# A transformer layer on eight cores: V products between score units, a bank of their own for each half, and half of Wo ahead of the last V product

**Profile.** The page is one execution under the profiler, slowest core; times in us unless marked ns, Lnnn a source line. Parts: engine busy times, 40 slices in busy tenths (PEclk is TensorE's granted clock), DMA queues, the critical chain, the costliest instruction groups (busy, mean ns, idle before and its releaser), DMA issues.

```text
span 94.2 us, 1535 instructions; the slowest of 8 cores (93.1 to 94.2 us)
## 1 busy us (share of the span) xinstructions
PE 82.0 (87%) x555; PEld 62.9 (67%) x556; DVE 70.0 (74%) x173; ACT 49.7 (53%) x90; POOL 29.6 (31%) x43
## 2 busy tenths in 40 slices
PE   4997999997899999999997978997999999997200
PEld 1343999997687687772562556634999999996100
DVE  4639856889567986969999904899979999370880
ACT  5013551169958599994699573973902222271310
POOL 7920197327062849693792000000000000000000
PEclk9999999999999999999999999999999999999985
DMA  2989999899999999981000000000000000000003
GB/s 29 197 208 352 317 314 303 282 374 322 342 335 348 322 359 354 316 275 51 0 0 7 0 0 0 0 0 0 0 0 0 7 0 0 0 0 0 0 3 111
DMA packets 2599, 13.02 MB, mean 138 GB/s; under 512 B 288, under 2 KB 800, under 8 KB 1696
## 3 DMA queue, kind: packets, MB, share of 16 engines
q1 hardware_dynamic: 2448, 12.80, 43.6%
q10 hardware_dynamic: 144, 0.13, 0.4%
HBM read 12.66 MB, written 0.26 MB: 137 GB/s over the span
## 4 chain that ended last, share of the span: by engine, by line
PE 55%; DMA 16%; DVE 9%; ACT 9%; SPq 4%; issue 3%; DVEq 0%; ACTq 0%
PE ps L946 16%; DMA gu_raw<-gu 16%; PE ps L830 7%; PE ps L851 6%; PE ps L959 6%; PE ps L865 5%; PE ps L734 3%; PE ps L887 2%; PE ps L832 2%; PE ps L906 2%; ACT kT L383 2%; PE ps L739 2%; ACT probs L439 2%; PE ps L854 2%; DVE stats L645 2%
## 5 line engine op out<-in xcount | busy, mean ns | idle before, releaser
L345 POOL TENSOR_TENSOR gul<-gu_raw,guh 128x256 fp32r<-128x256 f32 x24 | 19.8, 856 | 12.6 <-ACT guh L376 12.6
L439 ACT ACTIVATE probs<-ps 128x384 f32<-128x384 f32 (+1 forms) x24 | 11.8, 530 | 3.5 <-PE ps L854 3.4
L830 PE MATMUL ps<-kT,qT 128*128 128x256 f32 (+2 forms) x32 | 11.5, 407 | 0.3 <-ACT qT L390 0.3
L851 PE MATMUL ps<-qT,kT 128*128 128x256 f32 (+2 forms) x32 | 11.7, 411 | 0.0
L595 DVE TENSOR_REDUCE mx<-ps 128x1 f32<-128x512 f32 (+1 forms) x16 | 9.5, 619 | 2.9 <-PE ps L832 2.7
L782 PE MATMUL ps<-warm 128*128 128x512 bf16 x32 | 9.9, 466 | 1.4 <-POOL warm L313 1.3
L376 ACT ACTIVATE guh<-gu_raw 128x768 fp32r<-128x768 f32 x8 | 6.7, 843 | 2.8 <-DMA gu_raw<-gu 2.7
L851 PEld LDWEIGHTS ps<-qT,kT 128*128 128x128 f32 x32 | 6.3, 197 | 2.8 <-ACT probs L439 2.3
L782 PEld LDWEIGHTS ps<-warm 128*128 128x128 bf16 x33 | 3.7, 115 | 6.2 <-issue 3.0
L618 DVE TENSOR_TENSOR wdl<-wd_raw,wdh 128x1536 fp32r<-128x1536 f32 (+1 forms) x4 | 7.3, 1831 | 0.1
L854 PE MATMUL ps<-identb,maskb 128*128 128x128 bf16 x32 | 7.4, 230 | 0.0
(11 more groups left out here) (108 smaller groups left out, 185.0 us busy)
## 6 DMA issues: line engine op xcount, KB each, us to landing
gu_raw<-gu SPq DMA_DIRECT2D x2, 1536.0 KB, 16.6
wd_raw<-wd SPq DMA_DIRECT2D x1, 2816.0 KB, 16.6
gu_raw<-gu SPq DMA_DIRECT2D x1, 1408.0 KB, 25.0
x<-x SPq DMA_DIRECT2D x4, 256.0 KB, 5.7
wq<-wq SPq DMA_DIRECT2D x1, 1024.0 KB, 9.0
wo_raw<-wo SPq DMA_DIRECT2D x1, 1024.0 KB, 20.9
gu_raw<-gu SPq DMA_DIRECT2D x1, 1024.0 KB, 27.4
wk<-wk SPq DMA_DIRECT2D x1, 256.0 KB, 6.4
```

What stands on the lines that cost most here:

```text
L345: ins = pool.tensor_tensor(lo[:, cols], raw[:, cols], hi[:, cols], ALU.subtract)
L439: act.activation(probs[half][:, 2 * pair + e, o:end], ps[:, S_BANK[n % len(S_BANK)], 0:end - o], ACT.Exp, scale=float(SCALE)).then_inc(exp ...
L830: pe.matmul(ps[:, k, o:o + n], qT[:, j, qb * P:(qb + 1) * P], kT[:, j, e, 0:n], start=True, stop=False, skip_group_check=True)
L851: pe.matmul(ps[:, k, o:o + S - first], kT[:, j, e, kb * P:(kb + 1) * P], qT[:, j, first:S], start=True, stop=False, skip_group_check=True)
```

**Old kernel.**

| what | before |
|---|---|
| time, median of 3 runs | 96.66 us (96.39 to 96.83) |
| the profiled execution's own time | 96.25 us |
| its span on the slowest core (2) | 94.2 us (cores 93.1 to 94.2) |
| TensorE busy | 82.0 us, 87% of the span |
| VectorE busy | 70.0 us, 74% |
| ScalarE busy | 49.7 us, 53% |
| GpSimd busy | 29.6 us, 31% |
| chain that ended last, by engine | PE 55%, DMA 16%, DVE 9%, ACT 9% |
| attention's last steps on the chain, up to the second half's Wo products | to 60.6 us |

**Task.**

```python
q, k = _apply_rope(q, cos, sin), _apply_rope(k, cos, sin)
qg = q.reshape(bsz, NKV, G, q_len, HD)                       # NKV 8, G 4, HD 16
scores = jnp.einsum('bkgqd,bkvd->bkgqv', qg, k) * (1.0 / np.sqrt(HD))
scores = jnp.where(causal[None, None, None], scores, jnp.finfo(jnp.float32).min)
probs = jax.nn.softmax(scores.astype(jnp.float32), axis=-1).astype(dt)
out = jnp.einsum('bkgqv,bkvd->bkgqd', probs, v)
return out.transpose(...).reshape(bsz, q_len, HID) @ Wo.T
...
gate = jnp.einsum('bsh,ih->bsi', xf, w_gate)
up = jnp.einsum('bsh,ih->bsi', xf, w_up)
inter_q = jnp.trunc(jnp.clip(jax.nn.silu(gate) * up * 128.0, -128.0, 127.0)).astype(jnp.int8)
down = jnp.einsum('bsi,hi->bsh', inter_q.astype(jnp.float32), w_down)
...
x = x + _layernorm(attn(_layernorm(x)));  x = x + _layernorm(ffn(_layernorm(x)))
```

**Modification.** The order of the steps on TensorE and ScalarE changes from the third pair on. The first half's V products stand apart from each other between score units, and the second half's accumulate in bank 3 instead of sharing bank 0. Both Wo products of the first half stand ahead of the second half's last V product. The first half's `oT` copies go from ScalarE to VectorE. The rest parts of `gu20` and `gu21` go from VectorE to GpSimd, their high parts move behind the exponentials, and those of `gu31` to `gu33` move behind the load of the Silu table. The second split of `wd1` on VectorE stands behind the first half's copies, and `gu20` and `gu21` no longer stand there.

```diff
-S_BANK, PV_BANK, T_BANK = (4, 5, 6), 0, 7
+S_BANK, PV_BANK, T_BANK = (4, 5, 6), (0, 3), 7
-WO_BANK, O_BANK, OT_BANK, X2_BANK, DN_BANK = (3, 4), (1, 2), (5, 6), (6, 7), (6, 1)
-GU_BANK, QT2_BANK, WARM_BANK = ((2, 3), (4, 5)), (7, 0), 7
+WO_BANK, O_BANK, OT_BANK, X2_BANK, DN_BANK = (0, 1), (1, 2), (7, 6), (6, 7), (6, 1)
+GU_BANK, QT2_BANK, WARM_BANK = ((2, 3), (4, 5)), (7, 0), 5
...
-for j in range(NPAIR - 1):
+for j in range(2):
     for i in range(SU):
-        ATTENTION += [("S", j, i)] + [("M", (j + 1) * PU + LEAD + i)] * ((j + 1) * PU + LEAD + i < NPAIR * PU)
-        ATTENTION += [("V", 0, i)] * (j == 2 and i < TB) + [("T", j + 1)] * (i == T_AFTER)
-ATTENTION += [("S", 3, i) for i in range(3)] + [("O", 0), ("S", 3, 3), ("V", 1, 0), ("S", 3, 4), ("S", 3, 5)]
-ATTENTION += [("V", 1, 1), ("V", 1, 2), ("OT", 0), ("V", 1, 3), ("W", 0, 0), ("O", 1), ("W", 0, 1)]
+        ATTENTION += [("S", j, i), ("M", (j + 1) * PU + LEAD + i), ("T", j + 1)][0:2 + (i == T_AFTER)]
+ATTENTION += [("S", 2, 0), ("M", NPAIR * PU - 1), ("S", 2, 1), ("V", 0, 0), ("S", 2, 2), ("S", 2, 3), ("T", 3), ("V", 0, 1), ("S", 2, 4),
+              ("V", 0, 2), ("S", 2, 5), ("V", 0, 3), ("S", 3, 0), ("S", 3, 1), ("S", 3, 2), ("O", 0), ("V", 1, 0), ("S", 3, 3),
+              ("S", 3, 4), ("OT", 0), ("V", 1, 1), ("S", 3, 5), ("W", 0, 0), ("V", 1, 2), ("W", 0, 1), ("V", 1, 3), ("O", 1)]
...
-BETWEEN = {(0, 1): "gu03", (0, 3): "gu10", (1, 1): "gu11", (1, 3): "gu12", (2, 1): "gu13", (3, 0): "gu20", (3, 1): "gu21"}
+BETWEEN = {(0, 1): "gu03", (0, 3): "gu10", (1, 1): "gu11", (1, 3): "gu12", (2, 1): "gu13"}
...
-    SCALAR += [("O", 0)] * (j == 2)
-SCALAR += [("OT", 0), ("O", 1)]
+        SCALAR += [("O", 0)] * (j == 3 and i == 0)
+SCALAR += [("H", GU_LATE[0]), ("O", 1)]
...
-            for name in GU_EARLY:
+            for name in GU_EARLY + GU_LATE[0:2]:
...
-            for name in GU_LATE[LATE_ALONG:KD]:
+            for name in GU_LATE[1:KD - 1]:
                 high(name)
-            copy_oT(1, (0,))
+            copy_oT()
+            high(GU_LATE[KD - 1])
             act.preload_act_table(ACT.Sqrt)
-            for name in GU_LATE[KD:]:
-                high(name)
+            high(GU_LATE[KD])
             root(LN1)
...
             act.preload_act_table(ACT.Silu)
+            for name in GU_LATE[KD + 1:]:
+                high(name)
...
-                for name in (("wd0", "wd1"), ("gu20", "gu21"))[half]:
-                    (low if half else split_wd)(name)
+                split_wd(("wd0", "wd1")[half])
                 t4 = bank(O_BANK[half]).rearrange("p (b e d) -> p b e d", b=TB, d=2 * HD)
...
+                for part in ((0, 1), (1,))[half]:
+                    copy_oT(half, part)
...
-                    pe.wait_ge(*((pv_copied, 1) if half else (v_copied, 1)))
+                    pe.wait_ge(*((max_read, NPAIR * PU) if half else (v_copied, 1)))
...
-                pe.wait_ge(exp_done, NPAIR * SU)
+                pe.wait_ge(*((exp_done, NPAIR * SU) if half else (mt_copied, NPAIR)))
```

More of the change, by code:

```diff
@@ L87 @@
              ("T", 0)] + [("M", PU + u) for u in range(2, LEAD)]
-for j in range(NPAIR - 1):
+for j in range(2):
     for i in range(SU):
-        ATTENTION += [("S", j, i)] + [("M", (j + 1) * PU + LEAD + i)] * ((j + 1) * PU + LEAD + i < NPAIR * PU)
-        ATTENTION += [("V", 0, i)] * (j == 2 and i < TB) + [("T", j + 1)] * (i == T_AFTER)
-ATTENTION += [("S", 3, i) for i in range(3)] + [("O", 0), ("S", 3, 3), ("V", 1, 0), ("S", 3, 4), ("S", 3, 5)]
-ATTENTION += [("V", 1, 1), ("V", 1, 2), ("OT", 0), ("V", 1, 3), ("W", 0, 0), ("O", 1), ("W", 0, 1)]
+        ATTENTION += [("S", j, i), ("M", (j + 1) * PU + LEAD + i), ("T", j + 1)][0:2 + (i == T_AFTER)]
+ATTENTION += [("S", 2, 0), ("M", NPAIR * PU - 1), ("S", 2, 1), ("V", 0, 0), ("S", 2, 2), ("S", 2, 3), ("T", 3), ("V", 0, 1), ("S", 2, 4),
+              ("V", 0, 2), ("S", 2, 5), ("V", 0, 3), ("S", 3, 0), ("S", 3, 1), ("S", 3, 2), ("O", 0), ("V", 1, 0), ("S", 3, 3),
+              ("S", 3, 4), ("OT", 0), ("V", 1, 1), ("S", 3, 5), ("W", 0, 0), ("V", 1, 2), ("W", 0, 1), ("V", 1, 3), ("O", 1)]
 GU_EARLY, GU_LATE = [[f"gu{c}{k}" for c in cs for k in range(KD)] for cs in ((0, 1), (2, 3))]
-LATE_ALONG = 2
 WD_SPLIT = [f"wd{i}" for i in range(len(WD_CUT) - 1)]
-BETWEEN = {(0, 1): "gu03", (0, 3): "gu10", (1, 1): "gu11", (1, 3): "gu12", (2, 1): "gu13", (3, 0): "gu20", (3, 1): "gu21"}
+BETWEEN = {(0, 1): "gu03", (0, 3): "gu10", (1, 1): "gu11", (1, 3): "gu12", (2, 1): "gu13"}
 SCALAR = [("T", 0)]
@@ L343, in _ @@
                 for o in range(0, raw.shape[1], PIECE):
-                    cols = slice(o, o + PIECE)
+                    cols = slice(o, min(o + PIECE, raw.shape[1]))
                     ins = pool.tensor_tensor(lo[:, cols], raw[:, cols], hi[:, cols], ALU.subtract)
@@ L418, in _, with copy_oT @@
             high("gu02")
[L420 to L424, removed]
+            def copy_oT():
+                act.wait_ge(ot_psum, 2)
+                dst, src = oT_parts(1, 0)
+                act.activation(dst, src, ACT.Copy).then_inc(ot_copied[1], 1)
             for step in SCALAR:
@@ L443, in _ @@
                     act.wait_ge(pv_psum, TB * (half + 1))
-                    act.activation(pv_sb[half][:, :], bank(PV_BANK), ACT.Copy).then_inc(pv_copied, 1)
-                elif step[0] == "OT":
-                    copy_oT(0, (0, 1))
-            for name in GU_LATE[LATE_ALONG:KD]:
+                    act.activation(pv_sb[half][:, :], bank(PV_BANK[half]), ACT.Copy).then_inc(pv_copied, 1)
+            for name in GU_LATE[1:KD - 1]:
                 high(name)
-            copy_oT(1, (0,))
+            copy_oT()
+            high(GU_LATE[KD - 1])
             act.preload_act_table(ACT.Sqrt)
-            for name in GU_LATE[KD:]:
-                high(name)
+            high(GU_LATE[KD])
             root(LN1)
@@ L623, in split_wd, with copy_oT @@
                 low(name)
+            def copy_oT(half, part):
+                dve.wait_ge(ot_psum, half + 1)
+                dst, src = oT_parts(half, part)
+                dve.tensor_copy(dst, src).then_inc(ot_copied[half], 1)
             for half in range(2):
-                for name in (("wd0", "wd1"), ("gu20", "gu21"))[half]:
-                    (low if half else split_wd)(name)
+                split_wd(("wd0", "wd1")[half])
                 t4 = bank(O_BANK[half]).rearrange("p (b e d) -> p b e d", b=TB, d=2 * HD)
@@ L635, in _ @@
                                       ALU.mult).then_inc(o_ready, 1)
-            dve.wait_ge(ot_psum, 2)
-            dst, src = oT_parts(1, 1)
-            dve.tensor_copy(dst, src).then_inc(ot_copied[1], 1)
+                for part in ((0, 1), (1,))[half]:
+                    copy_oT(half, part)
             low("gu22")
@@ L860, in times_v @@
                 if kb == 0:
-                    pe.wait_ge(*((pv_copied, 1) if half else (v_copied, 1)))
+                    pe.wait_ge(*((max_read, NPAIR * PU) if half else (v_copied, 1)))
                 for i in range(HALF):
                     g = half * HALF + i
-                    ins = pe.matmul(ps[2 * HD * i:2 * HD * (i + 1), PV_BANK, kb * P:S], vone[:, kb, g, :],
+                    ins = pe.matmul(ps[2 * HD * i:2 * HD * (i + 1), PV_BANK[half], kb * P:S], vone[:, kb, g, :],
                                     probs_of(half, kb)[:, i, :], start=(kb == 0), stop=(kb == TB - 1),
@@ L884, in output @@
                         pe.wait_ge(w_loaded["wo"], 16)
-                        pe.wait_ge(max_read, NPAIR * PU)
                 for h in range(G // 2):
```

**Outcome.** Slower: a run takes 2.1% more time than it did.

The changed kernel took 98.95 us (median of 4 runs, 98.47 to 99.14) against 96.75 us (96.39 to 97.01) for the kernel before: ratio 1.0207, 95% interval 1.0157 to 1.0258. It is about 2.2 us slower. The profiled execution took 98.47 us, with spans from 94.6 to 96.4 us; TensorE was busy 82.6 us, 86% of the span, VectorE 69.4, ScalarE 49.6 and GpSimd 32.7. Timed once more beside the kernel before, the changed kernel gave 98.89 us, ratio 1.0223 (1.0172 to 1.0275).

The account below looks back on a forecast made before the run. A VectorE and TensorE chain runs from 61 us to the end, so the second half's normalisation start (57.13 us) decides; -1.4 + 1.0 + 0.55 + 0.35, or +0.5 us, gave 97.1 us, range 96.2 to 97.8.

Parts of the forecast that it names:

- the end would move only as far as the normalisation: Behind the second half's normalisation: one VectorE and TensorE chain runs to the end, with nothing later to absorb the +0.5 us.
- The sum to the normalisation: Up to the second half's normalisation: -1.4 + 1.0 + 0.55 + 0.35, or +0.5 us.
- The Wo product on the path: Ahead of the second half's last V product and transposes: a Wo product formerly hidden by VectorE's normalisation adds 1.0 us.
- Idle time of TensorE removed: Before the second half's normalisation: shorter waits for exponentials, V product and copies, plus smaller gaps, save 1.4 us.
- The first half's transposes waiting behind an exponential and the copy: At the first half's transposes: they now wait behind an exponential and ScalarE's copy, adding about 0.35 us.
- The second half's copy with nothing to do meanwhile: While ScalarE copies the second half's sums: TensorE has nothing left to do, adding about 0.55 us with both hand-overs.
- The split pieces between the last exponentials: On ScalarE between the last exponentials: split pieces of 0.8 us go, part of the 1.4 us saved.
- The late high parts behind the Silu table: Split pieces moved behind the last table load: they have slack in the gate and up products, with no cost added.
- The 0.1 us allowed for GpSimd's added work: On GpSimd: two added split pieces overlap VectorE's work, with 0.1 us allowed.
- ScalarE's waits for score units: On ScalarE: the 1.29 us wait for the next score unit shortens, as that unit no longer stands behind V products.
- The other side: Wo's half fits existing TensorE gaps, its 1.03 us costs nothing, time near 96.1 us; faster by over 0.5%: chance 0.24.

**Why the prediction was wrong.**

The prediction was 97.1 us, slower by about 0.4 us, with a range from 96.2 to 97.8 us; 98.95 us was measured, slower by 2.2 us. The direction was right and the size was not.

**The main cause.** The second product of the first half with Wo was put ahead of the second half's last V product and transposes, where its 1.06 us is on the path; before, it ran while VectorE normalised. With that one step moved back behind the transposes, and the rest of the change kept, the stretch from the last maximum product to the second half's normalisation fell from 16.29 to 15.09 us (15.05 in the kernel before) and the kernel took 96.78 us, ratio 0.9948. The same step had a second effect: with both of that half's Wo products already run, TensorE waited 0.81 and 1.23 us with 0.63 us of transposes between (0.81 and 0.36 us with the product moved back, where no core lost clock in that stretch), and on one core of one trace of this kernel and three of a second the granted clock then fell (0.64 and 0.57 to 0.59 of full over 4 us, where the other cores had 1.00). The time is that of the slowest core. With constant products in those waits and nothing else altered the stretch stayed at 16.29 us, the clock held on all eight cores there, and the time fell from about 98.9 to 98.03 us. So the lowered clock costs about 0.9 us by the times (1.2 to 1.3% by the ratios to the kernel before), and the longer stretch the other 1.24.

**The step that failed first: that the end would move only as far as the normalisation.** The prediction took everything behind the normalisation as unchanged ("nothing later to absorb it") and put the clock at nothing; the trace of the kernel before shows none lost there. On seven of eight cores of the changed kernel's trace that was right: reciprocals to Wo's first statistics took 3.51 us, as before. On the slowest core they took 63.18 - 58.41 = 4.77 us, 1.26 more. The Trainium skill, "TensorE: Matmul & The Clock Gate", Part 1, says that a monitor sets the array's clock at 1.2 or 2.4 GHz by how busy it has been lately. The runs agree as far as they go: on the slowest core the transposes back behind the waits took 1.08 us, and 0.63 us on a core where the clock held, and with the waits filled it held on every core. Why it held on seven cores with the same waits, they leave open.

**The sum to the normalisation was mis-sized: +0.5 forecast, +1.24 measured.** The direction of every term was right, and all sizes erred the same way; most of the miss is the waits that were added.
- The Wo product on the path: 1.0 forecast, 1.02 to 1.06 measured (TensorE's busy time in the stretch grew from 13.82 to 14.84 us).
- Idle time of TensorE removed: 1.4 forecast. The kernel before had TensorE at work for 13.82 of the 15.05 us, so its whole idle time, 1.23 us, was less than what was to be saved. Nearly all of it did go, about 1.2 us: of the changed kernel's 1.45 us of idle time in the stretch, all but 0.03 is the two new waits.
- The first half's transposes waiting behind an exponential and the copy: 0.35 forecast, 0.61 in the changed kernel's timeline. With the copy put ahead of the exponential the stretch was 0.63 us shorter.
- The second half's copy with nothing to do meanwhile: 0.55 forecast, 0.81 measured. The forecast took 0.41 us for such a copy from the chain of waits, which shows only the part of it that lay on the chain; in the timeline of the same trace the copy takes 0.61 us. With the Wo product run inside that wait the stretch fell to 15.15 us.

With the measured sizes the sum is -1.2 + 1.02 + 0.81 + 0.61 = +1.24 us.

**What held.** The split pieces between the last exponentials were a real loss: with the weight splits alone moved, the stretch fell from 15.05 to 14.38 us and the ratio was 0.9875. The three parts nearly add up: -0.67 for the splits, +1.20 for the Wo product (1.06, and 0.14 as it parts the last two V products, which side by side take less), and +0.63 for the late copy of the first half's sums make +1.16 of the 1.24 us. The late high parts behind the Silu table had slack, as forecast: from the first gate product to the last normalisation it is 24.90 us in the kernel before (core 2) and in the changed one (core 0). The 0.1 us allowed for GpSimd's added work did not show. ScalarE's waits for score units did not shorten in sum, as the prediction had it: on the slowest core they went from 3.4 to 5.5 us. They don't set the time by themselves: the kernel with the Wo product behind the transposes has 5.5 us of them too, and is no slower than the kernel before.

**The other side.** The prediction named one way to a faster kernel: that the Wo product fits gaps that TensorE has anyway. Where the change put it there was none. One place further on, behind the last V product, it does, but in a gap that the change itself had opened: 96.89 us, ratio 0.9975 (0.9945 to 1.0006).

**What stays open.** Some cores of the kernel before also show a low mean clock in some executions (16 of 232 core records at 0.971 or less), and its trace has no such core; where it loses the clock then is not known. In one other trace such a core fell early, to 0.50 between 11 and 14 us, so not every low mean is a fall behind the normalisation. Why some cores fall and others with the same waits don't was not settled either. The new banks and the first half's `oT` copies on VectorE were not timed alone; 0.08 us of the 1.24 is left for them.

**What to carry to other kernels.**

Independent work that fills a wait has to be listed behind the step that the wait follows, not ahead of it: one place too early the same product made the stretch 1.14 us longer than one place later, where it cost 0.06 us. Before such work is pulled forward, look at what it was hiding where it stood; taking both products away left two waits open, 0.81 and 1.23 us, and the second price was TensorE's clock. How long a piece of work takes is read from its row in the timeline, not from the chain of waits, which may hold a part of it. A change of several parts should be timed by parts: the splits alone took 0.67 us off the stretch, and the rest of the change put 1.91 us on it (14.38 to 16.29).

**What the runs showed of the hardware.**

The granted clock fell after two waits of TensorE of 0.81 and 1.23 us with 0.63 us of transposes between them, and only on some of the cores with the same waits: 1, 3 and 1 of 8 in the three traces that have both waits. The wait of 1.23 us alone (the Wo product inside the first wait) or 0.81 with 0.36 us (the product behind the transposes) lowered it there on no core of either trace, and in their 17 executions no core's mean clock was under 0.972, where 16 of 56 core records of the changed kernel had 0.971 or less. A low mean is not always this fall: the kernel with the waits filled had 4 of 80 core records so low, and the one in its trace fell between 11 and 14 us. One core with the lowered clock took 3.55 us for Wo products that take 1.99 us, and the four cores that fell in the two traces of the changed kernel ran 0.94 to 1.26 us longer from the reciprocals to Wo's first statistics.
